# Two expert tiles' products moved behind the last slot, and the last squaring moved ahead of its rounding

### What does this kernel compute?

```python
x = x + _layernorm(mixer(_layernorm(x)))          # 128 heads of 64, 8 groups
# at the end of the mixer, per group of 1024 channels:
g = y * silu(gate)
var = mean(gg * gg, axis=-1, keepdims=True)
g = (gg * rsqrt(var + EPS)) * norm_w
return g @ out_w.T
...
# then the experts (E=8, K=2, R=16):
weights, selected = top_k(x @ gate_w.T, K)
weights = softmax(weights)
result = x @ base_w.T + base_b
low = einsum('bsd,erd->ebsr', x, lora_A)
result = result + SCALING * einsum('ebsr,eor,bse->bso', low, lora_B, w_full)
x = x + _layernorm(result)
```

### What does the change do?

The expert products of tiles 10 and 11 (`LATE`) are taken out of their slots. Their first quarter product stands between `sum_squares` and the last output product, the rest behind the latter and ahead of tile 12. The closing steps of these tiles (`add_base`, `scale_fo`, `add_x1`, the stores) stand among those of the last row. Tiles 14 and 15 keep their input in `conv` and no longer in `raw` (`f_x`), and load it in slot 254. In slot 256 ScalarE squares the last pair first and rounds it then. Banks of the last row are named anew.

```diff
@@ -154,6 +154,8 @@
         BS = GROUPS * XC
         LAST = TILES - CH
 
+        LATE = (LAST - 2, LAST - 1)
+
         def is_pair(q):
             return 0 <= q < NPAIR
 
@@ -199,9 +201,10 @@
                 place(k + 1, n, "weigh")
                 k = open_slot(k + 2)
                 place(k, n, "fl")
-                k = open_slot(k + 1)
-                place(k, n, "ff")
-                place(k + 1, n, "f_out")
+                if n not in LATE:
+                    k = open_slot(k + 1)
+                    place(k, n, "ff")
+                    place(k + 1, n, "f_out")
         for b in range(1, BATCH):
             for t in range(CH):
                 n = CH * b + t
@@ -263,9 +266,11 @@
             if is_pair(k + 2):
                 add_item(("g", k + 2))
 
-        for step, t in (("ft", 0), ("fr", 0), ("ft", 1), ("fr", 1), ("ft", 2), ("fl", 0), ("ff", 0), ("fr", 2),
-                        ("ft", 3), ("fl", 1), ("ff", 1), ("fr", 3), ("fl", 2), ("ff", 2), ("fl", 3), ("ff", 3)):
-            add_item((step, LAST + t), {"fr": (pW, pY)[t % 2], "ff": pO[t]}.get(step))
+        for step, t, bank in (("ff", -2, pY), ("ff", -1, pA[0]), ("ft", 0, pA[1]), ("fr", 0, pW), ("ft", 1, pA[1]),
+                              ("fr", 1, pY), ("ft", 2, pA[0]), ("fl", 0, pA[1]), ("ff", 0, pO[0]), ("fr", 2, pW),
+                              ("ft", 3, pA[0]), ("fl", 1, pA[1]), ("ff", 1, pO[1]), ("fr", 3, pY), ("fl", 2, pA[0]),
+                              ("ff", 2, pO[2]), ("fl", 3, pA[1]), ("ff", 3, pO[3])):
+            add_item((step, LAST + t), bank)
         item_by = {n: key for key, n in item_at.items()}
         w_by = {n: key for key, n in w_at.items()}
 
@@ -283,7 +288,8 @@
             for which, step in ((2, "ff"), (1, "add_1"), (0, "f_stats")):
                 if k in at[step]:
                     f_at["stats", which, at[step][k]] = len(f_at) + 1
-        for which, t in ((0, 0), (0, 1), (1, 0), (0, 2), (1, 1), (0, 3), (1, 2), (1, 3), (2, 0), (2, 1), (2, 2), (2, 3)):
+        for which, t in ((0, 0), (0, 1), (1, 0), (0, 2), (2, -2), (1, 1), (0, 3), (1, 2), (2, -1), (1, 3),
+                         (2, 0), (2, 1), (2, 2), (2, 3)):
             f_at["stats", which, LAST + t] = len(f_at) + 1
 
         def is_split(kind, q):
@@ -372,6 +378,10 @@
             if n >= TILES - 2:
                 return S[:, 1, n - TILES + 2, :, :]
             return xnT[:, n % 2, :, :]
+
+        def f_x(n):
+
+            return conv[:, n % 2, :] if n >= TILES - 2 else raw[:, n % CH, :]
 
         def raw_place(n):
 
@@ -462,9 +472,11 @@
                     if n < CH:
                         sp.wait_ge(wc_lo, NSPLIT)
                         sp.wait_ge(wo_lo, BS)
+                    elif n < TILES - 2:
+                        sp.wait_ge(f_done, n - CH + 1)
                     else:
-                        sp.wait_ge(f_done, n - CH + 1)
-                    sp.dma_start(raw[:, n % CH, :], a["x"][n * P:(n + 1) * P, :]).then_inc(fx_in[n % CH], 16)
+                        sp.wait_ge(silued, conv_at["x", NPAIR - 1] + 1)
+                    sp.dma_start(f_x(n), a["x"][n * P:(n + 1) * P, :]).then_inc(fx_in[n % CH], 16)
 
                 def load_base():
                     sp.wait_ge(wc_lo, NSPLIT)
@@ -533,8 +545,13 @@
                         load_fx(at["f_load"][k])
                     if k in at["f_out"]:
                         store_out(at["f_out"][k])
-                    if NPAIR - 8 <= k < NPAIR - 4:
+                    if NPAIR - 8 <= k < NPAIR - 6:
                         load_fx(LAST + k - (NPAIR - 8))
+                    if k == NPAIR - 2:
+                        load_fx(TILES - 2)
+                        load_fx(TILES - 1)
+                for n in LATE:
+                    store_out(n)
                 for t in range(CH - 1):
                     store_out(LAST + t)
                 sp.wait_ge(f_last, 1)
@@ -668,6 +685,7 @@
                         pe.wait_ge(xdt_ok, XC * (u + 1) + 2)
                     else:
                         pe.wait_ge(state_ok, NPAIR)
+                        pe.wait_ge(y_ok, NPAIR)
                     for c in range(CH):
                         mm = pe.transpose(pW[:, c * P:(c + 1) * P], ssq[:, c * P:(c + 1) * P], ident[:, :])
                     mm.then_inc(ones_mm, 1)
@@ -821,6 +839,7 @@
                         turn_f(at["ft"][k])
                     if k == NPAIR:
                         sum_squares(u - 1)
+                        expert_base(LATE[0], 0, 1)
                     if is_pair(k - 1):
                         output(k - 1)
                     if 0 < k < NPAIR and p == 0:
@@ -834,13 +853,16 @@
                     if p == SCORE + 1 and u + 1 < UNITS:
                         turn_b(u + 1)
 
+                expert_base(LATE[0], 1, KT)
+                expert_low(LATE[0])
+                expert_base(LATE[1])
+                expert_low(LATE[1])
                 turn_f(LAST)
                 pe.wait_ge(ss_ok, UNITS)
                 route(LAST)
                 expert_base(LAST, 0, 2)
                 turn_f(LAST + 1)
                 expert_base(LAST, 2, KT)
-                pe.wait_ge(y_ok, NPAIR)
                 for t in range(1, CH):
                     route(LAST + t)
                     expert_base(LAST + t, 0, 2)
@@ -943,6 +965,7 @@
 
                 def square(q):
                     u, p = divmod(q, XC)
+                    act.wait_ge(g_ok, q + 1)
                     if p == 0:
                         if u > 0:
                             act.wait_ge(ones_mm, u)
@@ -1053,11 +1076,13 @@
                     u, p = divmod(k, XC)
                     if k > 0 and is_pair(k + 1):
                         silu_gate(k + 1)
+                    if k == NPAIR:
+                        square(k - 1)
                     if is_pair(k - 1):
                         hi(k - 1)
                     if p == SCORE + 2 and u + 1 < UNITS:
                         copy_bt(u + 1)
-                    if is_pair(k - 1) and p == 0:
+                    if is_pair(k - 1) and p == 0 and k < NPAIR:
                         square(k - 1)
                     if is_pair(k + 2):
                         decay_lag(k + 2)
@@ -1336,12 +1361,12 @@
                     f_scale(n, 0, x_tile(n), x_tile(n)).then_inc(f_scaled, 1)
                     dve.wait_ge(fx_in[n % CH], 16 * (n // CH + 1))
                     dve.wait_ge(f_scaled, n + 1)
-                    dve.tensor_add(raw[:, n % CH, :], raw[:, n % CH, :], x_tile(n)).then_inc(x1_ok, 1)
+                    dve.tensor_add(f_x(n), f_x(n), x_tile(n)).then_inc(x1_ok, 1)
                     dve.wait_ge(x1_ok, n + 1)
-                    moments(n, 1, raw[:, n % CH, :])
+                    moments(n, 1, f_x(n))
 
                 def norm_f(n):
-                    f_scale(n, 1, x_tile(n), raw[:, n % CH, :]).then_inc(f_norm, 1)
+                    f_scale(n, 1, x_tile(n), f_x(n)).then_inc(f_norm, 1)
 
                 def pick(n):
                     t = n % CH
@@ -1507,16 +1532,20 @@
                 add_1(LAST)
                 stats_f(LAST + 2)
                 norm_f(LAST)
+                add_base(LATE[0])
                 add_1(LAST + 1)
                 stats_f(LAST + 3)
                 norm_f(LAST + 1)
+                scale_fo(LATE[0])
                 pick(LAST)
                 add_1(LAST + 2)
                 weigh(LAST)
+                add_base(LATE[1])
                 norm_f(LAST + 2)
                 pick(LAST + 1)
                 add_1(LAST + 3)
                 weigh(LAST + 1)
+                scale_fo(LATE[1])
                 norm_f(LAST + 3)
                 pick(LAST + 2)
                 add_base(LAST)
@@ -1531,7 +1560,7 @@
                 scale_fo(LAST + 2)
                 scale_fo(LAST + 3)
                 dve.wait_ge(fo_scaled, TILES)
-                dve.tensor_add(x_tile(TILES - 1), x_tile(TILES - 1), raw[:, CH - 1, :]).then_inc(f_last, 1)
+                dve.tensor_add(x_tile(TILES - 1), x_tile(TILES - 1), f_x(TILES - 1)).then_inc(f_last, 1)
 
             @block.gpsimd
             def _(pool):
@@ -1601,7 +1630,7 @@
 
                 def add_x1(n):
                     pool.wait_ge(fo_scaled, n + 1)
-                    pool.tensor_tensor(x_tile(n), x_tile(n), raw[:, n % CH, :], ALU.add).then_inc(f_done, 1)
+                    pool.tensor_tensor(x_tile(n), x_tile(n), f_x(n), ALU.add).then_inc(f_done, 1)
 
                 pool.memset(ident[:, :], 0.0).then_inc(consts, 1)
                 pool.memset(mask[:, :], 1.0).then_inc(consts, 1)
@@ -1664,10 +1693,14 @@
                 root_f(LAST + 1, 0)
                 root_f(LAST, 1)
                 root_f(LAST + 2, 0)
+                root_f(LATE[0], 2)
                 root_f(LAST + 1, 1)
                 root_f(LAST + 3, 0)
+                add_x1(LATE[0])
                 root_f(LAST + 2, 1)
+                root_f(LATE[1], 2)
                 root_f(LAST + 3, 1)
+                add_x1(LATE[1])
                 root_f(LAST, 2)
```

### What did one profiled run look like?

How to read it: one execution, slowest core, us unless ns; L and a number is a source line. 1 busy time by engine, 2 the same in 40 slices (tenths; PEclk the granted TensorE clock), 3 DMA queues, 4 the chain that set the end, 5 groups by cost and what they waited for, 6 DMA issues and landing times.

```text
span 3304.6 us, 60399 instructions
## 1 busy us (share of the span) xinstructions
PE 3255.1 (99%) x20816; PEld 2653.2 (80%) x20816; DVE 2404.0 (73%) x4137; ACT 2618.1 (79%) x5073; POOL 1537.6 (47%) x1357
## 2 busy tenths in 40 slices
PE   7999999999999999999999999999999999999997
PEld 6888888878878778888887877888888787788885
DVE  7777778887777777777677776777767777666666
ACT  7999999898877777788877777778878777777782
POOL 4666676665444434444344433444343444333443
PEclk9999999999999999999999999999999999999998
DMA  7888888877765656656666555666666655666661
GB/s 267 282 288 288 291 301 279 271 273 272 242 213 201 216 200 211 230 203 211 221 216 217 195 197 204 223 231 211 210 221 213 213 205 198 204 210 220 225 225 42
DMA packets 272940, 746.78 MB, mean 226 GB/s; under 512 B 29952, under 2 KB 99840, under 8 KB 272512
## 3 DMA queue, kind: packets, MB, share of 16 engines
q1 hardware_dynamic: 272640, 742.93, 66.0%
HBM read 627.47 MB, written 115.34 MB: 225 GB/s over the span
## 4 chain that ended last, share of the span: by engine, by line
PE 92%; DVE 5%; issue 1%; ACT 1%; POOL 0%; DMA 0%; DVEq 0%; POOLq 0%; ACTq 0%
PE pA L587 45%; PE pO L656 20%; PE pY L612 7%; PE pW L635 5%; PE pY L623 5%; PE pW L598 4%; DVE conv L1124 2%; PE pA L759 1%; PE pY L681 1%; DVE S L1159 1%; PE pW L672 0%; DVE xdt L1172 0%; PE pY L689 0%; PE pO L759 0%; PE pA L741 0%
## 5 line engine op out<-in xcount | busy, mean ns | idle before, releaser
L587 PE MATMUL pA<-xT,Wc 128*128 128x512 f32 x6876 | 1706.1, 397 | 14.6 <-DVE conv L1124 8.2
L587 PEld LDWEIGHTS pA<-xT,Wc 128*128 128x128 f32 x6876 | 1264.6, 188 | 289.5 <-issue 25.4
L656 PE MATMUL pO<-Wo,gT 128*128 128x512 f32 x3072 | 778.2, 402 | 2.9 <-POOL gT L1570 1.5
L1124 DVE SCALAR_TENSOR_TENSOR conv<-pA,par,conv 128x511 f32<-128x511 f32 x954 | 711.6, 746 | 71.6 <-ACT conv L862 48.9
L656 PEld LDWEIGHTS pO<-Wo,gT 128*128 128x128 f32 x3072 | 565.2, 189 | 131.1 <-issue 12.5
L903 ACT ACTIVATE S<-S,tok 128x128 f32<-128x128 f32 x2048 | 627.6, 389 | 8.3
L1551 POOL TENSOR_TENSOR xw<-xdt,tok 128x384 f32<-128x384 f32 x256 | 222.5, 869 | 769.6 <-DVE xdt L1172 769.6
L1570 POOL TENSOR_TENSOR gT<-y,gT 128x512 fp32r<-128x512 f32 x256 | 348.4, 1361 | 485.8 <-ACT gT L942 485.5
L1579 POOL TENSOR_TENSOR ssq<-ssq,sq 128x512 f32<-128x512 f32 x222 | 314.7, 1418 | 290.9 <-ACT sq L954 290.7
L1180 DVE SCALAR_TENSOR_TENSOR y<-hsT,par,pY 128x512 f32<-128x512 f32 x256 | 190.7, 745 | 355.2 <-PE pY L623 355.2
L887 ACT ACTIVATE sgate<-pA 128x512 f32<-128x512 f32 x255 | 151.4, 594 | 366.9 <-PE pA L587 256.7
(11 more groups left out here) (183 smaller groups left out, 3263.1 us busy)
## 6 DMA issues: line engine op xcount, KB each, us to landing
Wc<-scratch_wc SPq DMA_DIRECT2D x432, 512.0 KB, 5.9
S<-scratch_cum SPq DMA_DIRECT2D x256, 512.0 KB, 4.5
EC<-scratch_ec SPq DMA_DIRECT2D x512, 192.0 KB, 5.9
Wo<-scratch_wo SPq DMA_DIRECT2D x192, 512.0 KB, 5.2
scratch_wc<-Wc SPq DMA_DIRECT2D x144, 512.0 KB, 5.2
scratch_wo<-Wo SPq DMA_DIRECT2D x64, 512.0 KB, 6.0
raw<-in_wc SPq DMA_DIRECT2D x73, 256.0 KB, 6.4
base<-in_wc SPq DMA_DIRECT2D x71, 256.0 KB, 6.4
```

What stands on the lines that cost most here:

```text
L587: mm = pe.matmul(bank_of[n][:, :], Wc[:, w % NW, wl, k, :], xT[:, (u // GROUPS) % 2, xl, k, :], start=(m == 0), stop=(m == 3 * KT - 1))
L656: mm = pe.matmul(pO[c][:, :], gT[:, gl, c * P:(c + 1) * P], Wo[:, q % NO, wl, :], start=(p == 0 and m == 0), stop=(p == XC - 1 and m == 2))
L1124: ins = dve.scalar_tensor_tensor(out=conv[:, t % 2, s:], in0=bank_of[n][:, 0:SEQ - s], scalar=tap_of(kind, q, TAPS - 1 - s), in1=conv[:, t ...
```

### How long did it take before?

| | |
|---|---|
| median of three runs | 3305.78 us |
| profiled execution | 3306.63 us, its span 3304.6 us |
| TensorE (PE) busy | 3255.1 us, 99% |
| ScalarE (ACT) busy | 2618.1 us, 79% |
| VectorE (DVE) busy | 2404.0 us, 73% |
| GpSimd (POOL) busy | 1537.6 us, 47% |
| chain that ended last | PE 92%, DVE 5% |

### Did it help?

The kernel needs nearly the same time, 0.28% less.

The changed kernel takes 3297.0 us (median of 8 runs, 3295.26 to 3300.34), the kernel before 3305.91 us on the same chip (median of 8). The ratio is 0.9972, its 95% interval 0.9961 to 0.9983: 8.9 us less, about 0.3%. The profiled execution took 3297.53 us, its span is 3295.4 us.

What follows compares the result with a forecast made beforehand. The prediction took TensorE to bound the kernel up to 3240 us. From 3305.8 us it subtracted 8.6 us (slots) and 2.2 us (tail), giving 3295.0 us, 8 in 10 between 3292.3 and 3298.0 us.

Steps and rivals of the forecast that it cites:

- 8.6 us from the slots: In the slots: taking out two tiles' expert products shortens the kernel by their TensorE cost, 4.30 us a tile, 8.6 us.
- The moved products are nearly free: Behind the last slot: about 7.7 us of products nearly fill TensorE's 7.70 us hole, the rest lies in the rounded-gate wait.
- the 1.1 us that had been forecast for it: First turn of tile 12: about 2 us sooner in VectorE's chain, but TensorE's queue holds it to 1.1 us sooner.
- Squaring first brings the chain forward by 2 us: Ahead of the row means: 0.53 us of ScalarE and one rounding leave the chain; VectorE's chain allows the turn 2 us sooner.
- VectorE becomes the limit: Behind the first turn: moved tiles add 4.2 us of VectorE work, a 3.06 us hole takes most; TensorE waits some 2 us.
- the tail's term: Behind the last slot: the third turn comes about 2.2 us sooner than before, and this carries through to the end.
- the clock would stay up: Behind the last slot, where TensorE ran at half clock until 3275 us: with the moved products its clock was expected to hold.
- The strongest way to the other side: Tail: added VectorE and GpSimd work paid in full, late products waiting, some 4 + 5 us; near 3306 us (within 0.2%: 0.04).

### Why was the prediction right, and where a term was off?

The forecast was 3295.0 us with a range of 3292.3 to 3298.0 us; 3297.0 us was measured. The sum was 8.6 us from the slots and 2.2 us from the tail (all that follows the last slot), 10.8 us; 8.9 us came, nearly all of it from the slots. The range was wide enough to hold a tail that gave almost nothing.

**Main cause: two tiles' products leave a TensorE-bound stretch and go into a stretch in which TensorE idled.** In the profile before, the products stood between 2778 and 2862 us, in a stretch (2000 to 2900 us) where TensorE was busy for 897.2 of 900 us at full clock, and they cost it 4.3 us a tile, 8.6 us in all. In the traces the slots end 8.77 us sooner; measured from an instruction near 134 us, so that the start of the execution plays no part, they are 8.9 us shorter. With the base products of the two tiles left out of their slots and nothing else altered, the kernel before went from 3306.63 to 3299.32 us, 7.3 us less where these instructions cost 6.9 us. So it is TensorE's time, and not the VectorE work that left the slots with the products. This term was right; where the 0.3 us beyond 8.6 us come from was not traced.

**"The moved products are nearly free" was right for TensorE's part.** They fill a wait of 7.70 us ahead of the first turn of tile 12 (the transpose that starts its expert step). With the base products left out of the changed kernel's tail, 6.9 us of work, it took 3296.9 us, 9.7 us under the kernel before instead of 8.9 us, and the intervals do not separate the two. The first turn came 1.0 us sooner, and the third no sooner. In the changed kernel the first turn comes 19.5 us behind the last product of the slots, before it was 20.6 us: the 1.1 us that had been forecast for it, with TensorE's queue holding it back.

What came with the products was not free. The third turn (tile 14) comes 31.5 us behind the last product of the slots with the change and 30.0 us behind it with the squaring put first and nothing moved. And with the products moved but ScalarE left in its old order, the kernel gained 6.5 us, where the slots alone are 8.9 us shorter.

**"Squaring first brings the chain forward by 2 us" was right.** With ScalarE's old order the accumulation of the last unit began 12.3 us behind the last product of the slots, with the new order 10.2 us. In time, the old order beside the moved products gave only 6.5 us of the 8.9 us. The intervals of the two overlap, and the traces carry the size. The 2.1 us has other parts than were counted. In the old order the rounding waited until TensorE had read the buffer it writes, and the squaring stood behind it: it started 7.4 us behind the last product of the slots, and 5.9 us with the change. This 1.5 us is about 1 us of that wait, which the forecast did not name, and the rounding. The other 0.65 us is a collision that went away: the addition into the sum of squares took 1.34 us beside GpSimd's subtraction and 0.69 us without it.

**"VectorE becomes the limit" was right.** The closing work of the two tiles stands ahead of the third turn in VectorE's list, and TensorE waits 2.79 us for that turn; some 2 us had been forecast. With this work narrowed to 128 of 512 columns the wait fell to 1.04 us, the third turn came 1.7 us sooner, and the kernel took 3294.2 us, 11.9 us under the kernel before.

**What was off: the tail's term, 2.2 us, and with it the step that the clock would stay up.** The third turn did come sooner in the profile, by 10.49 us on the clock of the trace (3279.62 to 3269.13 us) where the count gave 10.8. Of this, 8.77 us are the slots and 1.7 us the tail, where 2.2 us had been counted. But the 1.7 us did not carry through to the end: the spans differ by 9.2 us, so the tail gave 0.4 us. Three things stand behind this, and none of them was in the sum:

- In the profiled execution the clock halved again in the 2.79 us wait. The turn behind it took 1.11 us instead of 0.6, and four product instructions 2.51 instead of 1.72 us. From the third turn to the end passed 26.3 us, where the profiles of the kernel before and of all six variants have 24.9 or 25.0 us. With 2.6 us of spare products put into the wait, the third turn stayed where it was and the end came 1.4 us closer. The clock had been expected to stay up; it did so behind the first turn (granted 1.00) and not behind the new wait. The clock gate is told of by the Trainium skill ("TensorE: Matmul & The Clock Gate", section "What's actually happening"): the clock has two states, and activity decides between them. The trace agrees: the granted clock is 0.50 over the first 1.9 us behind the wait and 1.00 from 3273 us on, 0.80 over the 6.9 us as a mixture of both.
- Tile 10's last addition, which runs on GpSimd, held up a VectorE instruction in the chain. This cost 0.75 us ahead of the third turn. VectorE's list had been counted from its durations in the kernel before, where this neighbour was not there. No variant moved this addition away, so its price at the third turn is read from the trace and not shown by a change.
- The tail before was read from one execution with a long stretch at half clock, the 8 us from 3267 us at a granted 0.50. With only the products of the slots left out, and the same tail, these 8 us had 0.68, and the third turn came 31.7 us behind the last product of the slots instead of 33.2 us. Against that execution the change brings the third turn only 0.2 us sooner. So the tail's term had an uncertainty of 1.5 us from the start.

The strongest way to the other side, the late products and the closing work paid in full in the tail, did not come: the tail became 0.4 us shorter with them in it and the squaring put first.

### What carries over to other kernels?

Where one engine bounds a long stretch and idles in a short one, work that nobody waits for is worth its price on the bounding engine if it is moved from the first to the second. It keeps this worth only if the new place is empty on every engine that the work needs, and not only on the bounding one. Here TensorE had 7.70 us to spare and took 8.6 us of products almost free (0.8 us between the medians with and without 6.9 us of them, within the intervals), but the 4.2 us of VectorE work that came with them landed in a list that was nearly full and opened a new wait. A wait of TensorE costs itself and may cost the clock behind it, so the time behind a new wait is forecast at both clock levels.

### What did the runs show of the hardware?

**Nearly the same wait halves the clock in one execution and not in another.** The kernel with products late and ScalarE in its old order has nearly the same wait ahead of the third turn as the change, but its windows stay at full clock, and its turn takes 0.66 us instead of 1.11:

```profile
3270.90:3273.70 2.80, 0.04 (x1) 0.00 (x0) 2.65 (x10) 0.00 (x0) 0.58 (x2) 1.00 0.03 6
3273.70:3281.00 7.30, 7.25 (x31) 4.33 (x32) 6.73 (x29) 1.65 (x6) 2.81 (x5) 1.00 0.00 0
```

```profile
3273.75 0.66 PE L750 MATMUL pA<-ident,acc 128*128 128x128 f32 x4 [2.81 <-DVE acc L1349]
```

The eight executions of the change agree with this. The four of 3295.26 to 3296.47 us had a mean granted clock of 0.998, the four of 3297.53 to 3300.34 us had 0.997. The former are 9.4 to 10.7 us under the kernel before, near the 10.8 us of the forecast. Only one of the eight has a trace, so that the slower four all had their half clock at this wait is likely and not shown. With the wait filled the spread was 1.4 us instead of 5.1 us, with a mean clock of 0.998 in four of six executions and 0.997 in two.

**The rest of the spread arises in the first 134 us.** In the profiles of the change and of the four variants with the same slots, the last product of the slots starts between 3236.51 and 3240.14 us. From the instruction near 134 us to it, all five have 3103.6 to 3103.8 us. So the 3.6 us stand already at 134 us, where that instruction starts at 132.90 us in one and at 136.44 us in another, and 3100 us of slots repeat within 0.2 us. What moves the start was not tried.

**A GpSimd pass holds up a VectorE instruction of one column.** The two timelines of the changed kernel, GpSimd and VectorE:

```profile
3261.80 1.27 POOL L1633 TENSOR_TENSOR acc<-acc,raw 128x512 f32<-128x512 f32 x1
```

```profile
3262.17 0.91 DVE L1380 TENSOR_TENSOR gap<-top 128x1 f32<-128x1 f32 x1
...
3269.53 0.16 DVE L1380 TENSOR_TENSOR gap<-top 128x1 f32<-128x1 f32 x1
```

The subtraction of one column takes 0.16 us elsewhere and 0.91 us here, and it ends at 3263.08 us, when GpSimd's pass does (3261.80 + 1.27 = 3263.07). The copy and the maximum ahead of it, which began inside the same pass or just before it, kept their 0.29 and 0.16 us. The same subtraction for a later tile took 0.43 us and again ended with a GpSimd pass (3275.33 + 0.43 = 3275.76 us and 3274.25 + 1.50 = 3275.75 us). The Trainium skill has this as a lock ("SBUF — State Buffer", sections "SBUF: two separate sides" and "Who interferes with whom"): VectorE and GpSimd share a pair of ports that one of them holds for its whole instruction, and a VectorE operation with two inputs in SBUF needs it. The trace agrees: the instruction that waits is the one with two SBUF inputs, and it waits to the end of the other's pass.
